# Reciprocal of the mixer's denominator on ScalarE instead of VectorE, with VectorE's third top-k step moved up

**Profiler page.** How to read it: one execution, slowest core, us unless ns; L and a number is a source line. 1 busy time by engine, 2 the same in 40 slices (tenths; PEclk the granted TensorE clock), 3 DMA queues, 4 the chain that set the end, 5 groups by cost and what they waited for, 6 DMA issues and landing times.

```text
span 1815.1 us, 28075 instructions
## 1 busy us (share of the span) xinstructions
PE 1611.9 (89%) x8632; PEld 1318.6 (73%) x8632; DVE 1278.8 (70%) x4255; ACT 915.9 (50%) x1949; POOL 650.3 (36%) x1005
## 2 busy tenths in 40 slices
PE   6899999998499999977979999999999999998764
PEld 4677778776489999854647778777877777886543
DVE  3566776766247766324568899999999999987752
ACT  2444444543143222227656766667776667763331
POOL 1122322322101010125445656666655656542111
PEclk9899999999699999989999999999999999999877
DMA  9992000000696575644120000000000000000000
GB/s 261 289 289 75 13 18 13 12 13 20 236 304 206 180 205 164 191 166 141 34 79 1 14 20 19 19 14 7 19 20 19 20 13 7 8 14 13 7 7 12
DMA packets 145498, 143.47 MB, mean 79 GB/s; under 512 B 22609, under 2 KB 128546, under 8 KB 145095
## 3 DMA queue, kind: packets, MB, share of 16 engines
q1 hardware_dynamic: 128343, 119.78, 21.7%
q10 hardware_dynamic: 13936, 13.50, 2.3%
q0 software_dynamic: 3072, 8.39, 1.4%
HBM read 87.71 MB, written 53.94 MB: 78 GB/s over the span
## 4 chain that ended last, share of the span: by engine, by line
PE 28%; DVE 20%; issue 4%; ACT 2%; POOL 1%; DMA 0%; POOLq 0%; DVEq 0%; ACTq 0%
PE E_pK L2349 6%; PE E_pK L2308 3%; PE E_pS L2419 3%; DVE E_wk L1850 3%; PE E_pY L2470 3%; DVE E_ex L1782 2%; DVE E_m L1843 2%; PE E_pY L2296 2%; PE E_pU L2430 2%; PE E_pY L2439 2%; DVE E_st L1715 1%; PE E_pY L2308 1%; PE E_pT L2290 1%; PE E_pY L2359 1%; PE E_pU L2460 1%
## 5 line engine op out<-in xcount | busy, mean ns | idle before, releaser
L1296 ACT ACTIVATE F_uT<-F_puT,F_b 128x128 f32<-128x128 f32 x312 | 88.4, 371 | 203.3 <-PE F_puT L1353 149.1
L1353 PEld LDWEIGHTS F_puT<-F_hT,F_W 128*128 128x128 f32 x1248 | 148.7, 196 | 10.5 <-DVE F_hT L1091 8.5
L1353 PE MATMUL F_puT<-F_hT,F_W 128*128 128x128 f32 x1248 | 150.5, 280 | 6.1 <-DVE F_hT L1091 6.1
L1599 POOL TENSOR_SCALAR E_var<-E_mv 128x2 f32<-128x2 f32 x80 | 44.7, 559 | 307.9 <-DVE E_mv L1719 306.1
L1366 PE MATMUL F_py<-C_W,F_uT 128*128 x624 | 141.2, 379 | 0.6 <-DVE C_shared L1103 0.6
L1366 PEld LDWEIGHTS F_py<-C_W,F_uT 128*128 128x128 f32 x624 | 115.5, 190 | 15.1 <-issue 1.0
L2460 PE MATMUL E_pU<-E_xT,E_W 128*128 128x256 f32 x512 | 121.5, 393 | 5.0 <-ACT E_hid L2192 2.8
L2359 PE MATMUL E_pY<-E_Wcv,E_hid 128*128 128x256 f32 x512 | 116.6, 381 | 8.6 <-issue 8.2
L2470 PE MATMUL E_pY<-E_W,E_hid 128*128 128x256 f32 x512 | 118.3, 385 | 0.1
L2349 PE MATMUL E_pK<-E_cmix,E_Wck 128*128 128x256 f32 x512 | 116.3, 381 | 0.0
L2460 PEld LDWEIGHTS E_pU<-E_xT,E_W 128*128 128x128 f32 x512 | 100.8, 198 | 21.1 <-ACT E_hid L2192 3.6
(11 more groups left out here) (432 smaller groups left out, 4154.2 us busy)
## 6 DMA issues: line engine op xcount, KB each, us to landing
F_W<-in_L_ffn_W SPq DMA_DIRECT2D x39, 1024.0 KB, 5.9
sorted_x<-zero SPq DMA_DIRECT2D x8, 4096.0 KB, 31.9
C_W<-in_L_ffn_W ACTq DMA_DIRECT2D x8, 1024.0 KB, 7.1
F_xs<-sorted_x SPq DMA_DIRECT2D x39, 128.0 KB, 2.7
F_b<-in_L_ffn_b SPq DMA_DIRECT2D x39, 128.0 KB, 3.1
sorted_y<-C_shared ACTq DMA_DIRECT2D x39, 128.0 KB, 2.9
context_film<-E_W SPq DMA_DIRECT2D x16, 308.0 KB
out<-E_tB SPq DMA_DIRECT2D x16, 256.0 KB, 2.2
```

Source lines behind the costliest of these rows:

```text
L1296: last = nc.scalar.activation(uT[:, i % 2, f, :], p_uT[:, i % 2, half, (f % 4) * P:(f % 4 + 1) * P], ACT.Gelu, bias=b1[:, i % 2, f:f + 1])
L1353: last = nc.tensor.matmul(p_uT[:, i % 2, half, (f % 4) * P:(f % 4 + 1) * P], W1[:, i % WB, kb, f * P:(f + 1) * P], hT[:, i % 2, kb, :], st ...
```

**Old kernel.**

| what | value |
|---|---|
| time, median of 3 runs (lowest to highest) | 1825.05 us (1813.37 to 1829.73) |
| the profiled execution's own time | 1816.87 us |
| its span | 1815.1 us |
| busy: TensorE / VectorE / ScalarE / GpSimd | 1611.9 / 1278.8 / 915.9 / 650.3 us |
| granted TensorE clock, mean | 0.953 |
| reciprocals of the denominator, first and last start | 16, from 839.5 to 1622.1 us |
| one round, from reciprocal to reciprocal (1300.29 to 1353.93 us) | 53.64 us |

**Reference program.**

```python
# RWKV scan, one step of 16
ww = u + kt
qq = jnp.maximum(pp, ww)
e1 = jnp.exp(pp - qq)
e2 = jnp.exp(ww - qq)
out = (e1 * aa + e2 * vt) / (e1 * bb + e2)
...
x = x + jnp.einsum('tbc,oc->tbo', r * wkv, Wo)
# cross-attention, K_TOP = 32
topv, topi = jax.lax.top_k(scores, K_TOP)
probs = jax.nn.softmax(topv, axis=-1)
```

**Modification.** The reciprocal of `ex4[:, 0]` (128x512) leaves VectorE's list. ScalarE does it in two in-place activations, Ln and then Exp with scale -1, between `n_3` and `turned_3`. On VectorE `take(j, 2)` moves from behind `stats_E` to between `denominator` and `gated`.

```diff
-            def invert(t):
-                dve.wait_ge(d["den"], t + 1)
-                v.reciprocal(ex4[:, 0], ex4[:, 0]).then_inc(d["inv"], 1)
...
                 if t < B:
                     denominator(t)
-                    invert(t)
+                if 0 <= j < B:
+                    take(j, 2)
+                if t < B:
                     gated(t)
                 if 0 <= c < B:
                     finish(c)
                     stats_E(c)
-                if 0 <= j < B:
-                    take(j, 2)
                 if t < B:
                     residual(t)
...
+            def invert(t):
+                act.wait_ge(d["den"], t + 1)
+                a_.activation(ex4[:, 0], ex4[:, 0], ACT.Ln).then_inc(d["ln"], 1)
+                act.wait_ge(d["ln"], t + 1)
+                a_.activation(ex4[:, 0], ex4[:, 0], ACT.Exp, scale=-1.0).then_inc(d["inv"], 1)
...
                 if 0 <= i < B:
                     n_3(i)
+                if t < B:
+                    invert(t)
                 if 0 <= i < B:
                     turned_3(i)
```

More of the change, by code:

```diff
@@ L1501, in mixing_and_state_space @@
         d = semaphores(nc, ctx, "D", "init cols ag1 rs1 rsD h n1 T1 mA mB mix kp vp rp diff val gate r4 r123 ppn ex "
-                       "num den inv rw state op x1 ag2 rs2 n2 xx1")
+                       "num den ln inv rw state op x1 ag2 rs2 n2 xx1")
         z = semaphores(nc, ctx, "Dc", "T2 cA cB cmix rr gate2 kkp00 kkp01 kkp10 kkp11 rl00 rl01 rl10 rl11 kk0 kk1 vv0 vv g2 x")
```

**After the run.** Run time went up by 2.1%.

The changed kernel took 1854.81 us (median of 4 runs, 1849.74 to 1856.5), the kernel before beside it 1822.4 us: a ratio of 1.0207 (95% interval 1.0166 to 1.0248), so it is slower by 1.7 to 2.5%. The profiled executions spanned 1848.0 and 1815.1 us.

A forecast was written before the change was run, and what follows sets the result against it. It took a chain of waits to bound the stage, VectorE up to the attention average, then TensorE. A gain of 1.2 us over 13 full rounds, 15 us, less 1 or 2 us in the first three, gave 1811 us, range 1797 to 1830.

The forecast's parts named there:

- the price of the inverse on ScalarE: Between n_3 and turned_3: Ln and Exp cost about 0.60 us each, so the inverse comes at about 1304.3, against 1303.64 before.
- The strongest other way: Ln and Exp on ScalarE: two 1.28 us table loads a round delay GELU and TensorE; near 1840 us; slower by over 1%: 0.12.
- The idle time that was to stand against the wait: TensorE's 1.48 us of idling for the attention average in a round, set against a 2 to 3 us hold-up from table loads.
- ScalarE's extra work falls mostly into its wait ahead of the turned rows: ScalarE ahead of turned_3: its extra 1.2 us falls mostly into an existing wait and shouldn't hold up the feed-forward block.
- The first three rounds may lose 1 or 2 us: The first three rounds: function tables on ScalarE may cost 1 or 2 us there.
- The average comes 1.2 us earlier: Attention average on VectorE: residual moves from 1311.93 to about 1310.75, average comes 1.2 us earlier, which TensorE's idle time can use.
- 15 us over 13 rounds: Whole kernel: the 1.2 us won in each of 13 full rounds sums to 15 us.

**Why the prediction was wrong.**

The main cause: each new function brought ScalarE a table load, 1.28 us ahead of Ln and 1.28 us ahead of Exp, in all 16 rounds. With one set loaded that serves both functions, and everything else as in the change, the kernel took 1816.92 us, equal to the kernel before (ratio 1.0014) where the change took 1854.81 us (ratio 1.0207).

- *What failed: the price of the inverse on ScalarE.* The prediction forecast 1811 us and counted Ln and Exp as two activations of 0.60 us in every full round, with a loss to tables only in the first three. They took 0.63 us each, and the two loads took twice as long as they: 3.8 us in all. So the set in place behind the mixer's Exp did not serve Ln, nor the one loaded for Ln the Exp behind it. The Trainium skill, in "ScalarE: Activation LUTs", section "Table sets: the hidden batching unit", has an Ln followed by an Exp cost one load, since one set has both. The trace disagrees for this program: 2 loads a round, until that set was loaded by hand, and then none at this place.
- *The strongest other way was named, with too small a chance and too small a price.* It was given 0.12 (slower by over 1%) and read: two loads a round put the inverse 7.3 us after the start of the denominator's sum and hold TensorE up by 2 to 3 us. Measured: 7.4 us (1318.09 to 1325.49) and 2.41 us. Its price, 1 us a round and 1840 us, was too low. The idle time that was to stand against the wait, 1.48 us, gave back 0.79 us only (it shrank to 0.69 us), and a round grew by 1.88 us; in 5 of the 12 rounds from round 3 on TensorE ran part of the matmuls behind the wait at half clock, and the round grew by up to 3.16 us.
- *That ScalarE's extra work falls mostly into its wait ahead of the turned rows and doesn't hold up the feed-forward block* holds for the two activations (with the one set loaded, TensorE has no wait there) and not for the loads. With Ln and Exp and their loads put into the kernel before, on a tile that nobody reads, it took 1836.73 us, 1.0109 times as long, with the same wait of 2.41 us: ScalarE's own list holds TensorE up, even where nothing needs the inverse.
- *"The first three rounds may lose 1 or 2 us".* The opening, from the first denominator to the first feed-forward block, lost 16.6 us. ScalarE reaches the inverse only behind the next round's mixes, and in the opening VectorE has little else to do: it waits 11.93, 10.74 and 6.95 us for the inverse in rounds 0 to 2, where the reciprocal took 3.35 us. With two Copies in place of Ln and Exp, so without loads, the opening still lost 7.2 us.
- *"The average comes 1.2 us earlier", 15 us over 13 rounds.* All five parts run together in 12 rounds (4 to 15) and not in 13, as the output begins in round 4; but the larger miss is in the 1.2 us. The residual did come 1.2 us earlier, once the loads were gone. But a full round fell only from 53.63 to 53.41 us, as VectorE's product of mask and exponentials grew from 0.80 to 1.78 us under GpSimd's addition of x1. With that addition cut to 16 columns the round took 52.42 us, the forecast 1.2 us less; the same cut in the kernel before left the round at 53.63 us. The addition did not come earlier with VectorE's steps: GpSimd works from the denominator's sum to it almost without a gap, 14.9 us before and 14.8 us with the one set, so it begins 4.54 us after the residual instead of 3.38 us, and the product, 1.2 us earlier, meets it. That GpSimd's list sets this point is read from the two timelines and wasn't tested by itself.

So even with the loads at the inverse gone, little is left of the forecast gain: a ratio of 1.0014 with one set for both functions and of 0.9975 with two Copies. The rounds from round 3 on win 0.2 us each (round 3 itself 3.3 or 3.5 us), and the opening takes 7.2 us more with the Copies and 14.5 us more with the one set. With the one set, what follows the start of the twelfth feed-forward block was 6.5 us shorter in the profiled execution; why is not shown.

**What to carry to other kernels.**

Before a function goes to ScalarE, write down the order of functions there and, from a profile of a trial, count the loads of a round, rather than go by what one set could serve; where one set serves all neighbours, load it by hand and look whether the loads are gone. A late engine costs not only whoever waits for the result but also whatever stands behind in its own list: here that was most of the full rounds' loss. When a step is to come earlier, look also at the steps of a third engine that do not move with it and that it will now meet.

**What the runs showed of the hardware.**

TensorE's clock answered to a wait of the same length in two ways. This is the granted clock (the figure behind the columns of busy time, TensorE's first) over the first half of the feed-forward block, in two neighbouring rounds of the changed kernel, each behind 2.41 us of idle time:

```profile
1326.40:1330.10 3.70, 3.68 (x17) 3.27 (x18) 3.63 (x4) 3.68 (x11) 1.83 (x2) 1.00 0.01 2
1381.90:1387.30 5.40, 5.37 (x17) 4.45 (x18) 4.65 (x8) 4.89 (x13) 2.29 (x4) 0.68 0.00 0
```

A share of 1.00 is 2.4 GHz throughout; 0.68 is a stretch of which part ran at 1.2 GHz, and the matmuls took 1.7 us longer (5.41 instead of 3.72 us). What decides between the two is not shown. In the kernels without the wait, these matmuls stayed at 3.62 us in all twelve rounds from round 3 on.

VectorE's product of mask and exponentials, which reads two tiles in SBUF, waited for GpSimd's addition of x1 under way: with one set loaded for both functions it began 0.15 us behind the addition and ended 0.66 us after it, in 1.78 us instead of 0.80 us; in the changed kernel's round at 1336.59 us it began 0.71 us behind the addition and ended 0.66 us after it too, in 1.22 us. The delay, 0.98 and 0.42 us, follows what was left of the addition, 1.12 and 0.56 us. The Trainium skill, in "SBUF — State Buffer", section "SBUF: two separate sides", calls the port pair that the two share an exclusive lock, held by whichever starts first; the trace agrees, with 0.66 us behind the addition's end in both cases.
